# A recommendation tower on one core: one-hot rows of 568 columns, later transposes, and b2 by one float32r product

## The chip, the cores and the metric

The kernel runs on one core of a Trainium2 chip. The metric is the device time of one execution in microseconds; the profile adds one execution recorded by the hardware profiler, whose span from the first to the last instruction is slightly shorter than its own time.

## The reference

There are 512 samples. Each has 26 ids into 26 tables of 128-wide float32 rows (tables of 1,000 to 125,000 rows) and 128 dense features. The 27 vectors of a sample are multiplied with each other, and the 351 products above the diagonal stand between two copies of the dense features as the input of a small MLP:

```python
e = stack([tbl_0[ids[:, 0]], ..., tbl_25[ids[:, 25]]], axis=1)      # 512 x 26 x 128
combined = concatenate([dense[:, None, :], e], axis=1)              # 512 x 27 x 128
inter = einsum('bfd,bgd->bfg', combined, combined)[:, iu, ju]       # 351 pairs
h = concatenate([dense, inter, dense], axis=1)                      # 512 x 607
h = maximum(h @ W_top1 + b_top1, 0)                                 # 607 -> 512
h = maximum(h @ W_top2 + b_top2, 0)                                 # 512 -> 256
y = h @ W_top3                                                      # 256 -> 1
```

## The kernel before

The batch is four tiles of 128 samples. All vectors are wanted transposed, with the feature dimension on the partitions, in one tile `et` (27 features, padded to 32, for each of the 512 samples).

Twelve of the small tables (`ONEHOT`, at most 1,024 rows) are looked up by products. The ids of a table lie on all partitions (`ids_bc`, 512 columns). VectorE compares them with the row number of each partition, once for each of 8 chunks of 128 table rows, into one of 8 slots of `onehot` (L560): 96 one-hots in all, `("oh", x)` in both engines' orders. TensorE multiplies each with a chunk of the table, twice, since the table is split in a rounded float32r part `tab_hi` (ScalarE, L500, 24 halves) and the rest `tab_lo` (VectorE, a subtraction, L547, 24 of them, `("split", h)`). The two products (L403 and L405) add up in PSUM, banks 6 and 7 in turn; when the 8 chunks of a table are through, a copy puts the result into `et` (`("copy", i)`, L506 on ScalarE, L590 on VectorE). TensorE may begin table i only when copy i-2 is out, since the bank is the same; the code waits for the first i-1 copies. VectorE writes one-hot x only when chunk x-8 is done (`chunk_done`).

The other 14 tables are gathered: GpSimd issues 56 indirect DMAs (L371), 14 for each tile of samples, each 128 rows, in 16 groups of 4, 4, 3 and 3 features. So group 3 ends with gather 14, group 7 with gather 28, group 9 with gather 36 and group 10 with gather 39. There are 10 slots for groups. TensorE transposes a group against the identity (`("group", g)`, L415) into bank 4 when its DMAs are in, and ScalarE or VectorE copies it to `et` (L515, L594).

Behind the one-hot stage comes the tail. For each of four tiles TensorE computes small grams (`("gram", n, piece)`, L435 for tile 0, two samples at once, L439 for the others), ScalarE or VectorE evacuates them (`evac`, L525, L604), VectorE selects the pairs that are wanted (`select`, L614), TensorE runs the first MLP layer in four blocks (`("mlp1", t, c)`, L456), ScalarE applies bias and ReLU (`relu`, L534), TensorE runs the second layer (`("mlp2", t)`, L473) and VectorE multiplies by W_top3 and sums (L619). `b2` is added by a float32 product of the identity with `b2_bc` (b2 on all partitions) as the first product into the bank (`bias2`, L465).

What sets the order of the work is written by hand: the lists `PE_ORDER`, `ACT_ORDER` and `DVE_ORDER`, each executed in order by its engine; a step that waits holds all steps behind it. GpSimd issues the gathers in order. SyncE's queue issues the ids and tables of the twelve looked-up tables, held back by `onehot_ready` (ids of table i wait for 8(i-3) one-hots) and by `tab_lo_ready`, and behind the ids of table 11 (L305) the rest of W_top1, W_top2, b1, W_top3 and last b2 (L347), all three small ones on `small_in`.

## Time and profile before

| | us |
|---|---|
| median of 3 runs | 119.74 |
| lowest and highest | 118.23, 121.43 |
| the profiled execution's own time | 116.58 |
| its span | 114.8 |
| PE busy in the span | 100.1 |
| VectorE busy | 81.2 |
| GpSimd busy | 69.1 |
| ScalarE busy | 61.7 |

The profiled execution is one run; its own time lies below the three timed ones. Busy times of PE contain overlaps of pipelined instructions, so that a product that is issued every 0.23 us has a duration of 0.40 us; the distance from start to start says more than the duration. The same holds for VectorE, whose next instruction starts before the last one has ended. L numbers are lines of the kernel.

### The profile page before, as it was taken

The page shows a single profiled execution, that of the slowest core. Times are in us where ns is not written, and L with a number is a line of the kernel's source. Part 1 is how long each engine was busy: PE and PEld are TensorE (multiplying, and loading weights), DVE is VectorE, ACT ScalarE, POOL GpSimd, SP SyncE. Part 2 cuts the span into 40 slices and gives each one's busy share as a digit, 9 for nine tenths or more (in the row PEclk, how much of TensorE's full clock was granted, in tenths as well). Part 3 has the DMA queues.
Part 4 walks back from the last instruction along what each step waited for, and adds up shares of the span by engine and source line. Part 5 has one row for each costly group of instructions (what it writes and reads, how often), then busy time and mean ns, then how long its engine had stood idle before and what let it go on. Part 6 is the DMA issues. An engine that isn't in the chain of part 4 may idle for free.

```text
span 114.8 us, 3369 instructions
## 1 busy us (share of the span) xinstructions
PE 100.1 (87%) x1374; PEld 85.1 (74%) x1374; DVE 81.2 (71%) x206; ACT 61.7 (54%) x116; POOL 69.1 (60%) x64
## 2 busy tenths in 40 slices
PE   4946999967069999999999989769999999999991
PEld 4935888753057888886888779569988998987990
DVE  4399999999806999999999614868701896098001
ACT  7944697858022795886356031978632840293220
POOL 3778788887777777778788777777774000000000
PEclk9999999999967999999999999999999999999999
DMA  1699997976867189799211121232122000000000
GB/s 47 214 392 388 398 339 201 316 286 118 318 216 267 59 286 282 236 336 222 69 30 46 26 70 47 51 71 53 47 64 56 9 0 6 0 6 6 0 0 1
DMA packets 7135, 16.00 MB, mean 139 GB/s; under 512 B 1872, under 2 KB 2128, under 8 KB 7120
## 3 DMA queue, kind: packets, MB, share of 16 engines
q1 hardware_dynamic: 5328, 12.12, 31.2%
q0 software_dynamic: 1792, 3.67, 11.4%
q8 instruction: 11, 0.18, 0.7%
q14 instruction: 4, 0.03, 0.1%
HBM read 15.78 MB, written 0.00 MB: 138 GB/s over the span
## 4 chain that ended last, share of the span: by engine, by line
PE 41%; POOL 31%; issue 10%; DMA 7%; ACT 5%; DVE 3%; DVEq 0%
POOL gathered L371 31%; PE acc L456 15%; DMA gathered<-in_tbl,ids_i 5%; PE acc L439 5%; ACT g_sb L525 5%; PE acc L405 5%; PE acc L403 5%; PE acc L473 5%; PE acc L435 4%; PE acc L415 3%; DVE g_sb L614 2%; DMA ids_i<-in_ids 2%; DVE et L590 1%; PE acc L465 1%; DVE acc L619 0%
## 5 line engine op out<-in xcount | busy, mean ns | idle before, releaser
L371 POOL DMA_INDIRECT gathered<-in_tbl,ids_i x56 | 68.1, 1215 | 18.1 <-issue 16.8
L560 DVE TENSOR_SCALAR onehot<-ids_bc,rowid 128x512 fp32r<-128x512 int32 x96 | 40.3, 485 | 5.2 <-PE acc L405 3.4
L403 PE MATMUL acc<-onehot,tab_hi 128*128 128x512 f32 x96 | 39.4, 411 | 3.0 <-DVE tab_lo L547 2.6
L405 PE MATMUL acc<-onehot,tab_lo 128*128 128x512 f32 x96 | 38.3, 399 | 0.0
L403 PEld LDWEIGHTS acc<-onehot,tab_hi 128*128 128x128 f32 x96 | 18.6, 194 | 7.4 <-DVE tab_lo L547 2.9
L405 PEld LDWEIGHTS acc<-onehot,tab_lo 128*128 128x128 f32 x96 | 18.6, 194 | 3.6
L515 ACT ACTIVATE et<-acc 128x512 f32<-128x512 f32 (+1 forms) x13 | 13.4, 1028 | 10.5 <-PE acc L415 10.4
L525 ACT ACTIVATE g_sb<-acc 27x128 f32<-27x128 f32 x48 | 12.9, 268 | 9.4 <-PE acc L435 4.4
L506 ACT ACTIVATE et<-acc 128x512 f32<-128x512 f32 x11 | 12.6, 1142 | 9.7 <-PE acc L405 9.7
L500 ACT ACTIVATE tab_hi<-raw 128x512 fp32r<-128x512 f32 x24 | 14.7, 641 | 5.5 <-DMA raw<-in_oh_tables 3.7
L456 PE MATMUL acc<-g_sb,w_sb 128*128 128x128 f32 x128 | 16.9, 275 | 0.0
L547 DVE TENSOR_TENSOR tab_lo<-raw,tab_hi 128x512 fp32r<-128x512 f32 x24 | 15.6, 683 | 1.0 <-ACT tab_hi L500 0.9
L614 DVE COPY_PREDICATED g_sb<-in_ring,acc 27x128 f32<-27x128 int32 x48 | 14.2, 296 | 2.6 <-ACT g_sb L525 1.6
L456 PEld LDWEIGHTS acc<-g_sb,w_sb 128*128 128x128 f32 x128 | 15.6, 192 | 0.0
L415 PE MATMUL acc<-ident,gathered 128*128 128x128 f32 x56 | 9.2, 283 | 5.3 <-DMA gathered<-in_tbl,ids_i 5.3
L534 ACT ACTIVATE h1t_sb<-acc,b_sb 128x128 f32<-128x128 f32 x16 | 5.7, 365 | 13.0 <-PE acc L456 12.9
L415 PEld LDWEIGHTS acc<-ident,gathered 128*128 128x128 f32 x56 | 6.7, 143 | 7.6 <-issue 6.5
L439 PE MATMUL acc<-et 128*32 128x27 f32 x768 | 9.8, 195 | 0.9 <-issue 0.7
L439 PEld LDWEIGHTS acc<-et 128*32 128x32 f32 x768 | 8.3, 110 | 3.0 <-issue 2.0
L619 DVE SCALAR_TENSOR_TENSOR acc<-acc,w_bc 128x256 f32<-128x256 f32 x4 | 1.7, 432 | 12.1 <-PE acc L473 12.1
L604 DVE COPY g_sb<-acc 27x128 f32<-27x128 f32 x16 | 4.6, 286 | 4.7 <-PE acc L439 3.8
L473 PE MATMUL acc<-w_sb,h1t_sb 128*128 128x256 f32 x32 | 7.7, 382 | 0.0
(28 smaller groups left out, 54.3 us busy)
## 6 DMA issues: line engine op xcount, KB each, us to landing
raw<-in_oh_tables SPq DMA_DIRECT2D x12, 512.0 KB, 5.5
ids_bc<-in_ids_t SPq DMA_DIRECT2D x12, 256.0 KB, 4.4
w_sb<-in_w1g SPq DMA_DIRECT2D x4, 256.0 KB, 5.5
gathered<-in_tbl,ids_i POOLq DMA_INDIRECT x56, 4.2
w_sb<-in_w SPq DMA_DIRECT2D x1, 512.0 KB, 6.0
dense<-in_dense_t SPq DMA_DIRECT2D x1, 256.0 KB, 6.0
w_sb<-in_w1d SPq DMA_DIRECT2D x1, 256.0 KB, 4.7
raw<-in_w1d SPq DMA_DIRECT2D x1, 256.0 KB, 4.9
```

Source lines behind the costliest of these rows:

```text
L371: pool.indirect_dma_start(out=gathered[:, g % GATHER_SLOTS, a * DIM:(a + 1) * DIM], out_offset=None, in_=tables[s], in_offset=bass.Indirec ...
L403: nc.tensor.matmul(oh_bank(i), tab_hi[:, h % TAB_SLOTS, cc * DIM:(cc + 1) * DIM], rows, start=(c == 0), stop=False)
L405: last = nc.tensor.matmul(oh_bank(i), tab_lo[:, h % TAB_SLOTS, cc * DIM:(cc + 1) * DIM], rows, start=False, stop=(c == CHUNKS - 1))
L415: last = nc.tensor.transpose(bank(4)[:, a * P:(a + 1) * P], gathered[:, g % GATHER_SLOTS, a * DIM:(a + 1) * DIM], ident[:, :])
L439: last = nc.tensor.matmul(gram_dst(n, s, j), e, e[:, 0:F], start=True, stop=True)
L456: last = nc.tensor.matmul(h1_bank(c), w1_sb[:, k, c * P:(c + 1) * P], x, start=(n == 0), stop=(n == KT))
L473: last = nc.tensor.matmul(h2_ps, h1t_sb[:, t % 2, c, :], w2_sb[:, c, :], start=False, stop=(c == BLOCKS - 1))
L500: nc.scalar.activation(tab_hi[:, h % TAB_SLOTS, :], raw[:, raw_slot(i), half * HALF:(half + 1) * HALF], ACT.Copy)\
L525: last = nc.scalar.activation(g_block(n, s, q), gram_block(n, s, SPAN + KT * q), ACT.Copy)
L547: nc.vector.tensor_tensor(tab_lo[:, h % TAB_SLOTS, :], raw[:, raw_slot(i), half * HALF:(half + 1) * HALF], f32(tab_hi[:, h % TAB_SLOTS, :] ...
L560: nc.vector.tensor_scalar(onehot[:, x % OH_SLOTS, :], ids_bc[:, i % IDS_SLOTS, :], rowid[:, c:c + 1], None, ALU.is_equal).then_inc(onehot_ ...
L614: last = nc.vector.copy_predicated(g_block(n, s, q), mask, gram_block(n, s, KT * q))
```

## The change

There are three parts.

- `ids_bc` and `onehot` get 568 columns instead of 512, and VectorE compares all 568 each time. The 56 more columns of ids are set to zero once (`pads`). The DMAs still write 512 columns and TensorE still reads 512.
- The three orders are rewritten. In TensorE's, the groups 0 to 8 stand 3 to 9 chunks later, group 9 stands ahead of chunk 90 instead of behind chunk 95, group 10 ahead of the first gram instead of inside it, and the tail's steps are shuffled. Some steps change engine: copy 11 goes to ScalarE, the copies of groups 9 and 14 to VectorE and of groups 10 and 15 to ScalarE, and evacuations of tiles 0 and 3 change too. VectorE's one-hots and subtractions come in another interleaving: before one-hot 63 stand 19 subtractions instead of 16.
- `b2` is split in a rounded part (`b2_hi`, a copy on ScalarE that stands ahead of copy 8 and waits for `small_in`) and a rest on the upper 64 partitions (`b2_lo` on VectorE). A matrix `b2_rows` with ones in rows 0 and 64 (three memsets on VectorE ahead of the first one-hot) adds them in one float32r product at the start of each `mlp2`, which waits there for `y_ready`. The last step of VectorE writes its products to SBUF (`y_terms`) instead of PSUM.

Helpers for halved one-hot copies (`HALVED = 0`, `half_chunk`, `COPIES`) come in too, but no order calls them.

```diff
+OH_WIDE = OH_COLS + 56
...
-EVAC_BY = ["AAAV", "AAAA", "VAVA", "VAAA"]
-
-GROUP_BY = "AAAAAAAAAAVAVAAV"
-ONEHOT_BY = "AAAAAAAAAAAV"
+EVAC_BY = ["AAVA", "AAAA", "VAVA", "AVVA"]
+
+GROUP_BY = "AAAAAAAAAVAAVAVA"
...
 PE_ORDER = [
-    ("group", 0), ("oh", 9), ("oh", 10), ("oh", 11), ("oh", 12), ("oh", 13), ("oh", 14), ("oh", 15), ("oh", 16),
-    ("oh", 17), ("oh", 18), ("oh", 19), ("group", 1), ("oh", 20), ("oh", 21), ("oh", 22), ("oh", 23), ("oh", 24),
-    ("oh", 25), ("oh", 26), ("group", 2), ("oh", 27), ("oh", 28), ("oh", 29), ("oh", 30), ("oh", 31), ("oh", 32),
-    ("oh", 33), ("group", 3), ("oh", 34), ("oh", 35), ("oh", 36), ("oh", 37), ("oh", 38), ("oh", 39), ("oh", 40),
-    ("oh", 41), ("oh", 42), ("oh", 43), ("oh", 44), ("group", 4), ("oh", 45), ("oh", 46), ("oh", 47), ("oh", 48),
-    ("oh", 49), ("oh", 50), ("oh", 51), ("oh", 52), ("oh", 53), ("oh", 54), ("oh", 55), ("group", 5), ("oh", 56),
...
-    ("oh", 90), ("oh", 91), ("oh", 92), ("oh", 93), ("oh", 94), ("oh", 95), ("group", 9), ("bias2", 0),
-    ("gram", 0, 0), ("gram", 0, 1), ("gram", 0, 2), ("gram", 0, 3), ("gram", 0, 4), ("group", 10), ("gram", 0, 5),
-    ("gram", 0, 6), ("gram", 0, 7), ("gram", 1, 0), ("gram", 1, 1), ("gram", 1, 2), ("group", 11), ("gram", 1, 3),
-    ("gram", 1, 4), ("gram", 1, 5), ("gram", 1, 6), ("gram", 1, 7), ("mlp1", 0, 0), ("mlp1", 0, 1), ("group", 12),
-    ("gram", 2, 0), ("mlp1", 0, 2), ("gram", 2, 1), ("gram", 2, 2), ("mlp1", 0, 3), ("gram", 2, 3), ("mlp1", 1, 0),
-    ("group", 13), ("gram", 2, 4), ("gram", 2, 5), ("mlp2", 0), ("gram", 2, 6), ("gram", 2, 7), ("group", 14),
-    ("mlp1", 1, 1), ("mlp1", 1, 2), ("mlp1", 1, 3), ("bias2", 1), ("group", 15), ("mlp2", 1), ("gram", 3, 0),
-    ("gram", 3, 1), ("gram", 3, 2), ("mlp1", 2, 0), ("mlp1", 2, 1), ("gram", 3, 3), ("gram", 3, 4), ("gram", 3, 5),
...
+    ("oh", 9), ("oh", 10), ("oh", 11), ("oh", 12), ("oh", 13), ("oh", 14), ("oh", 15), ("oh", 16), ("oh", 17),
+    ("group", 0), ("oh", 18), ("oh", 19), ("oh", 20), ("oh", 21), ("oh", 22), ("oh", 23), ("oh", 24), ("oh", 25),
+    ("oh", 26), ("oh", 27), ("group", 1), ("oh", 28), ("oh", 29), ("oh", 30), ("oh", 31), ("oh", 32), ("group", 2),
+    ("oh", 33), ("oh", 34), ("oh", 35), ("oh", 36), ("oh", 37), ("oh", 38), ("oh", 39), ("oh", 40), ("group", 3),
+    ("oh", 41), ("oh", 42), ("oh", 43), ("oh", 44), ("oh", 45), ("oh", 46), ("oh", 47), ("oh", 48), ("oh", 49),
+    ("oh", 50), ("oh", 51), ("group", 4), ("oh", 52), ("oh", 53), ("oh", 54), ("oh", 55), ("oh", 56), ("oh", 57),
...
+    ("oh", 74), ("oh", 75), ("group", 7), ("oh", 76), ("oh", 77), ("oh", 78), ("oh", 79), ("oh", 80), ("oh", 81),
+    ("oh", 82), ("oh", 83), ("oh", 84), ("oh", 85), ("oh", 86), ("group", 8), ("oh", 87), ("oh", 88), ("oh", 89),
+    ("group", 9), ("oh", 90), ("oh", 91), ("oh", 92), ("oh", 93), ("oh", 94), ("oh", 95), ("group", 10),
+    ("gram", 0, 0), ("gram", 0, 1), ("gram", 0, 2), ("gram", 0, 3), ("group", 11), ("gram", 0, 4), ("gram", 0, 5),
+    ("gram", 0, 6), ("gram", 0, 7), ("gram", 1, 0), ("gram", 1, 1), ("gram", 1, 2), ("group", 12), ("gram", 1, 3),
+    ("gram", 1, 4), ("gram", 1, 5), ("gram", 1, 6), ("mlp1", 0, 0), ("gram", 1, 7), ("gram", 2, 0), ("group", 13),
+    ("mlp1", 0, 1), ("mlp1", 0, 2), ("gram", 2, 1), ("gram", 2, 2), ("gram", 2, 3), ("group", 14), ("gram", 2, 4),
+    ("mlp1", 0, 3), ("gram", 2, 5), ("gram", 2, 6), ("mlp2", 0), ("gram", 2, 7), ("group", 15), ("mlp1", 1, 0),
+    ("mlp1", 1, 1), ("gram", 3, 0), ("gram", 3, 1), ("gram", 3, 2), ("gram", 3, 3), ("gram", 3, 4), ("mlp1", 1, 2),
+    ("mlp1", 1, 3), ("gram", 3, 5), ("gram", 3, 6), ("gram", 3, 7), ("mlp2", 1), ("mlp1", 2, 0), ("mlp1", 2, 1),
+    ("mlp1", 2, 2), ("mlp1", 2, 3), ("mlp1", 3, 0), ("mlp2", 2), ("mlp1", 3, 1), ("mlp1", 3, 2), ("mlp1", 3, 3),
+    ("mlp2", 3),
...
-        ids_bc = sb("ids_bc", [P, IDS_SLOTS, OH_COLS], i32)
+        ids_bc = sb("ids_bc", [P, IDS_SLOTS, OH_WIDE], i32)
-        onehot = sb("onehot", [P, OH_SLOTS, OH_COLS], f32r)
+        onehot = sb("onehot", [P, OH_SLOTS, OH_WIDE], f32r)
+        y_terms = sb("y_terms", [P, H2])
+        b2_split = sb("b2_split", [P, H2], f32r)
+        b2_rows = sb("b2_rows", [P, P], f32r)
...
-            return bank(5)
+            return bank(5)[:, 0:H2]
...
-                sp.dma_start(ids_bc[:, i % IDS_SLOTS, :], ids_t[i, :].partition_broadcast(P))\
+                sp.dma_start(ids_bc[:, i % IDS_SLOTS, 0:OH_COLS], ids_t[i, :].partition_broadcast(P))\
-                rows = onehot[:, x % OH_SLOTS, :]
+                rows = onehot[:, x % OH_SLOTS, 0:OH_COLS]
...
-            def bias2(t):
-                if t == 0:
-                    pe.wait_ge(small_in, 48)
-                else:
-                    pe.wait_ge(y_ready, t)
-                nc.tensor.matmul(h2_bank()[:, 0:H2], ident[:, :], b2_bc[:, :], start=True, stop=False)
-
             def mlp2(t):
                 if t == 0:
                     pe.wait_ge(w2_in, 16)
-                h2_ps = h2_bank()[:, 0:H2]
+                    pe.wait_ge(b2_rows_ready, 3)
+                    pe.wait_ge(b2_lo_ready, 1)
+                else:
+                    pe.wait_ge(y_ready, t)
+
+                nc.tensor.matmul(h2_bank(), b2_rows[:, :], b2_split[:, :], start=True, stop=False)
+                h2_ps = h2_bank()
                 for c in range(BLOCKS):
                     pe.wait_ge(h1_relu, BLOCKS * t + c + 1)
                     last = nc.tensor.matmul(h2_ps, h1t_sb[:, t % 2, c, :], w2_sb[:, c, :], start=False,
                                             stop=(c == BLOCKS - 1))
...
+            def b2_hi():
+                act.wait_ge(small_in, 48)
+                nc.scalar.activation(b2_split[:, :], b2_bc[:, :], ACT.Copy).then_inc(b2_hi_ready, 1)
...
+                    dve.wait_ge(ids_padded, 1)
                 if x >= OH_SLOTS:
                     dve.wait_ge(chunk_done, x - OH_SLOTS + 1)
                 nc.vector.tensor_scalar(onehot[:, x % OH_SLOTS, :], ids_bc[:, i % IDS_SLOTS, :],
                                         rowid[:, c:c + 1], None, ALU.is_equal).then_inc(onehot_ready, 1)
+
+            def pads():
+
+                nc.vector.memset(ids_bc[:, :, OH_COLS:OH_WIDE], 0).then_inc(ids_padded, 1)
...
+            def b2_rows_set():
+
+                nc.vector.memset(f32(b2_rows[:, :]), 0.0).then_inc(b2_rows_ready, 1)
+                dve.wait_ge(b2_rows_ready, 1)
+                nc.vector.memset(f32(b2_rows[0:1, :]), 1.0).then_inc(b2_rows_ready, 1)
+                nc.vector.memset(f32(b2_rows[P // 2:P // 2 + 1, :]), 1.0).then_inc(b2_rows_ready, 1)
+
+            def b2_lo():
+                dve.wait_ge(b2_hi_ready, 1)
+                nc.vector.tensor_tensor(b2_split[P // 2:P, :], b2_bc[P // 2:P, :], f32(b2_split[P // 2:P, :]),
+                                        ALU.subtract).then_inc(b2_lo_ready, 1)
+
             def mlp2(t):
                 dve.wait_ge(h2_ready, t + 1)
-                nc.vector.scalar_tensor_tensor(out=h2_bank()[:, H2:2 * H2], in0=h2_bank()[:, 0:H2], scalar=0.0,
+                nc.vector.scalar_tensor_tensor(out=y_terms[:, :], in0=h2_bank(), scalar=0.0,
                                                in1=w3_bc[:, :], op0=ALU.max, op1=ALU.mult, accum_out=y[:, t:t + 1])\
                   .then_inc(y_ready, 1)
...```

In ScalarE's order the steps around `b2_hi` are now:

```python
("split", 22), ("group", 6), ("b2_hi",), ("copy", 8), ("split", 23), ("group", 7), ("copy", 9), ("group", 8),
("copy", 10), ("copy", 11), ("group", 10), ("group", 11), ("evac", 0, 0), ("evac", 0, 1), ("evac", 0, 3),
```

## Rows read from the trace of the kernel before

**Rows 1.** The page, the chain that ended last: shares by engine.
```profile
PE 41%; POOL 31%; issue 10%; DMA 7%; ACT 5%; DVE 3%; DVEq 0%
```

**Rows 2.** Stretches: us, busy (x) PE PEld DVE ACT POOL, PEclk, DMA, GB/s.
```profile
32.50:36.00 3.50, 3.50 (x10) 2.90 (x11) 0.93 (x2) 1.48 (x2) 2.76 (x3) 0.51 0.84 314
...
76.70:93.20 16.50, 16.45 (x357) 15.04 (x358) 8.91 (x29) 10.56 (x33) 8.49 (x9) 1.00 0.17 43
```

**Rows 3.** Waits: who waits <- releaser: us in total, times, longest.
```profile
PE acc L415 <- DMA gathered<-in_tbl,ids_i: 5.3, 3, 4.2
```

**Rows 4.** Timeline, PE: start us, us, instruction [idle before <-releaser].
```profile
27.91 0.40 PE L405 MATMUL acc<-onehot,tab_lo 128*128 128x512 f32 x1
...
32.49 0.79 PE L415 MATMUL acc<-ident,gathered 128*128 128x128 f32 x3 [4.19 <-DMA gathered<-in_tbl,ids_i]
...
53.42 0.52 PE L415 MATMUL acc<-ident,gathered 128*128 128x128 f32 x3 [0.18 <-DMA gathered<-in_tbl,ids_i]
```

**Rows 5.** Groups by shape, busy us, mean ns, idle before <-releasers.
```profile
L371 POOL DMA_INDIRECT gathered<-in_tbl,ids_i x56 | 68.1, 1215 | 18.1 <-issue 16.8 <-DMA ids_i<-in_ids 1.3
...
L560 DVE TENSOR_SCALAR onehot<-ids_bc,rowid 128x512 fp32r<-128x512 int32 x96 | 40.3, 485 | 5.2 <-PE acc L405 3.4 <-DMA ids_bc<-in_ids_t 1.8
...
L506 ACT ACTIVATE et<-acc 128x512 f32<-128x512 f32 x11 | 12.6, 1142 | 9.7 <-PE acc L405 9.7
```

**Rows 6.** Timeline of VectorE in the one-hot stage.
```profile
5.62 3.25 DVE L560 TENSOR_SCALAR onehot<-ids_bc,rowid 128x512 fp32r<-128x512 int32 x8 [1.76 <-DMA ids_bc<-in_ids_t]
...
20.71 2.48 DVE L547 TENSOR_TENSOR tab_lo<-raw,tab_hi 128x512 fp32r<-128x512 f32 x4
...
36.36 4.04 DVE L560 TENSOR_SCALAR onehot<-ids_bc,rowid 128x512 fp32r<-128x512 int32 x10
...
63.77 0.69 DVE L585 TENSOR_TENSOR w_sb<-w_sb,raw 128x512 f32<-128x512 f32 x1
```

**Rows 7.** Timeline of GpSimd: gathers 12, 22, 28 and 41 of 56.
```profile
20.42 3.69 POOL L371 DMA_INDIRECT gathered<-in_tbl,ids_i  x1 [0.30 <-issue]
...
37.66 1.28 POOL L371 DMA_INDIRECT gathered<-in_tbl,ids_i  x1 [0.30 <-issue]
...
47.05 1.01 POOL L371 DMA_INDIRECT gathered<-in_tbl,ids_i  x1 [0.30 <-issue]
...
68.07 0.94 POOL L371 DMA_INDIRECT gathered<-in_tbl,ids_i  x1 [0.30 <-issue]
```

**Rows 8.** Timeline of VectorE from 47.3 to 47.5 us.
```profile
46.99 0.95 DVE L560 TENSOR_SCALAR onehot<-ids_bc,rowid 128x512 fp32r<-128x512 int32 x2
```

**Rows 9.** The gathered tile: its DMAs from issue to landing.
```profile
DMA to landing us min/median/max: 2.4/4.2/6.2
```

**Rows 10.** Timeline of PE, start of the tail.
```profile
66.69 2.54 PE L435 MATMUL acc<-et 128*64 128x54 f32 x80 [0.45 <-DVE et L590]
...
76.72 0.46 PE L456 MATMUL acc<-dense,w_sb 128*128 128x128 f32 x2 [0.69 <-DVE g_sb L614]
```

**Rows 11.** The chain in order of time: start us, us, what.
```profile
54.17 0.23 PE acc L405
...
65.14 0.25 PE acc L405
...
69.24 0.48 PE acc L415 x3
...
110.25 0.43 PE acc L465 x2
```

**Rows 12.** Timeline of SyncE: table 11's ids, then b2.
```profile
45.95 0.33 SPq L305 DMA_DIRECT2D ids_bc<-in_ids_t  x1
...
48.90 0.64 SPq L347 DMA_DIRECT2D b_bc<-in_b  x1
```

**Rows 13.** The b_bc tile (b2): its DMA from issue to landing.
```profile
DMA to landing us min/median/max: 6.9/6.9/6.9
```

102 lines of the change are left out of this document (69 added, 33 removed), and 33 rows, old and new, of tables (DVE_ORDER, PE_ORDER).

## The prediction

> **What bounds the kernel now.** I read the chain of waits first: 31% of the span is GpSimd's issue of indirect gathers, and 41% TensorE [rows 1]. Then the stages: from 9.5 to 65.4 us PE multiplies one-hot rows with tables, from 65.4 us on it does grams and the MLP and is nearly gapless: 16.45 of 16.5 us busy between 76.7 and 93.2 [rows 2]. So in the tail every TensorE microsecond counts; in the one-hot stage it is open who sets the pace.
>
> There PE stands still for gathers in three places, 5.3 us in all [rows 3]; the largest is group 3, at 32.49 instead of some 28.1 us, after which the granted clock is 0.51 for about 3.5 us, so that ten operations fill a stretch that needs about 2.3 us at full clock [rows 2, 4]. VectorE is the other candidate. Ten one-hots that run back to back take 4.04 us with 0.48 for the last, a pitch of (4.04-0.48)/9 = 0.396 us; four subtractions take 2.48, with the same tail of 0.08 a pitch of 0.60 [rows 5, 6]. 96 x 0.396 + 24 x 0.60 = 52.4 us, from 5.62 us on: 58.0. It ends at 63.77 [rows 6], so 5.7 us are waits, most of them made by PE's own waits, as one-hot slots come free late. Per chunk (one of 96: a one-hot, two products) VectorE needs 52.4/96 = 0.546 us, PE 2 x 0.227 and ten groups at about 0.5 among 96, 0.505 [rows 11]: VectorE is what is left if PE's waits go. PE's last one-hot product ended at 65.39 [rows 11].
>
> GpSimd's rows hold the point of the change. A gather alone takes 0.94 us and 0.30 to the next: a cycle of 1.245 [rows 7]. In a run of one-hots it takes 1.28, a cycle of 1.58, which is four one-hot pitches (4 x 0.396 = 1.584) [rows 6, 7]. Three would be 1.188, too short for 1.245. The gathers are caught in step with VectorE. All 56 lose 68.1 - 56 x 0.94 = 15.5 us [rows 5].
>
> **The parts.** *Width 568.* No row shows how a one-hot's pitch grows with its width, so I bound it: if all of it grew with the columns it would be 0.396 x 568/512 = 0.439, if none 0.396. I take 0.425, two thirds of the way up, since a part of each instruction is fixed. That costs VectorE 96 x 0.029 = 2.8 us (bounds 0 and 4.1), on its path: floor 5.62 + 52.4 + 2.8 = 60.8 us. TensorE still reads 512 columns, so nothing is added there.
>
> The gain is GpSimd's: three pitches are now 3 x 0.425 = 1.275, longer than 1.245, and a gather can run in step with three, 1.275 in place of 1.584. Pitches from 0.415 up allow it. From the first one-hot to the 39th gather some 25 gathers run in pure one-hot stretches: 25 x 0.31 = 7.7 us earlier. The subtractions hold gathers too: one took 3.69 us beside four of them [rows 6, 7]; the new order has pairs mostly, I count nothing for it. The 39th gather (the last of group 10, TensorE's 69.2 us now) is then in near 61.5 to 62 us.
>
> *Pads, b2_rows, b2_hi, b2_lo.* Four small memsets ahead of the first one-hot, of 224 columns and three of 128; the nearest row is the 512-column one-hot, 0.48 us [rows 5], so at most 1.9 us, more likely half of it. VectorE idles 1.76 us there until 5.62 [rows 6], so nothing; without that idle time 1 us. b2_lo, a subtraction behind dense_sum, lies under the 1.1 us in which PE waits for the last copy: nothing; uncovered 0.7 us.
>
> *Later transposes.* Groups 0 to 8 move 3 to 9 chunks later (group 3 from after chunk 33 to after 40, group 7 from 71 to 75). A chunk takes VectorE (0.425 x 4 + 0.60)/4 = 0.575 us, so group 3 comes near 5.6 + 41 x 0.575 + 1 = 30.2 us, group 7 near 50.3. They were in at 32.4 and 53.3 [rows 4]; with gathers 2 to 3 and 5 us earlier they are in at 29.5 to 30.5 and 48.5. Issue to landing is 2.4 to 6.2 us [rows 9]. No step of 4.2 us is left, and so no half clock: PE's 5.3 + about 1.2 us go. What is late next is VectorE: 60.8 plus about 0.7 of waits for tab_hi and slots, and PE half a chunk to one behind: 62.2 us for the one-hots' end, were it not for b2_hi. A PE wait under 1 us is absorbed, as PE needs 0.505 us per chunk and VectorE 0.575.
>
> *b2_hi.* It waits in ScalarE's order for b2, SP's last load, and copy 8 is queued behind it, and chunk 80 in PE's order waits for copy 8 (two banks in turn). Now b2 is issued at 48.90, 2.95 us behind the ids of table 11, which wait for one-hot 63, and lands 6.9 us later, at 55.8 [rows 12, 13]. In the new order one-hot 63 has 19 subtractions ahead of it: 5.62 + 64 x 0.425 + 19 x 0.60 + 0.7 = 44.9; b2 is issued near 47.9 and in near 54.4 (some 6.5 us; 52 if a quieter queue takes 4 us). Chunk 80's one-hot stands at 5.62 + 81 x 0.425 + 21 x 0.60 + 0.7 = 53.4. ScalarE: 54.4 + 0.5 for b2_hi (estimate, half of a 512-column copy) + 1.14 for copy 8 [rows 5] = 56.0; PE idles some 2.5 us, then is the slower one: 56.0 + 16 x 0.454 + two groups 1.1, with 0.1 for the wait = 64.5. VectorE is 8 slots ahead and doesn't feel it. If b2 is in by 52, the end is 62.2. I take the rows' landing: one-hots end at 64.5, not 65.4: **-0.9 us** (bounds -3.2 and +0.3, b2 as late as now).
>
> *Copy 11 to ScalarE, group 9 to VectorE, group 10 before the first gram.* The gram began 1.3 us behind the one-hots, for a copy on VectorE [rows 10]; on ScalarE it is 1.14 us [rows 5]: 1.4, so +0.1. Group 10's three transposes, 0.48 us [rows 11], fall under it: -0.48. The order then waits for group 10's gather, which it didn't before. The first MLP product starts 10.0 us behind the first gram [rows 10], the time of that gram, its evacuations and selections; these are as many, with the third instead of the fourth evacuation on VectorE, and as much gram work lies beneath: 0, bounds -1 and +1.
>
> *b2.* It was two PE operations, 0.43 us [rows 11], four times; the first was covered. A float32r product of 512 columns is one operation, issued every 0.23 [rows 11]; for 256, bounds 0.11 and 0.23, I take 0.12. Three times 0.43 less four times 0.12: **-0.8 us**. Each product now waits for y where mlp2 starts, and y is in by then: VectorE's 0.43 us stands long before, except for mlp2(2), where VectorE finishes all selections of tile 3 first; but mlp1(3, 0) ahead of it needs the same selections. Scratch in SBUF instead of PSUM: 0.
>
> Sum: -0.9 + 0.1 - 0.5 - 0.8 = **-2.1 us**, from a profiled execution of 116.58 (span 114.8) to 114.5; without b2_hi's wait -4.4, 112.2. The median shown is 119.74, 3.2 above it; carried over, 117.6 and 115.3. I say **117.2**, as some of that excess will be gather waits that go.
>
> **Does the step of three hold?** Here I chose. At 0.396 each gather starts 0.11 us after a one-hot's start (37.66 against 36.36 + 3 x 0.396 = 37.55) and waits that one-hot out. The lengthening moves this to 0.11 - 0.03 = 0.08. One gather started 0.06 after a one-hot (47.05 against 46.99) and took only 1.01: it got in first, the one-hots' gap there being 0.46 [rows 7, 8]. So 0.06 gets in and 0.11 doesn't; 0.08 lies between. If it gets in, cycles are 1.275; if not, it waits for a longer one-hot and needs four pitches, 1.70. What tips it for me is the plain count, 1.275 against 1.245, and that phases move with every subtraction.
>
> A rule speaks against the change. A gather beside one-hots takes 1.28 us and alone 0.94 [rows 7]. The Trainium skill (SBUF — State Buffer, "Who interferes with whom") says that VectorE and GpSimd share a port pair as an exclusive lock, held for a whole instruction; by that a longer one-hot blocks longer, and the sum would be the second rival's. By the same section subtractions with two SBUF inputs hinder only GpSimd's reads; the 3.69 us gather beside four of them shows that this is no small thing here.
>
> **Rivals.** *A: the gathers keep their present pace* (wider one-hots give nothing). For it: the caught rhythm is one of several phases, and subtractions break it. Group 9's gathers, in by 65 us (its transposes ran without a wait behind the last chunk), now stand ahead of chunk 90: 65 + 0.5 + 6 x 0.454 = 68.2, then group 10 in at 69.2; the gram starts at 69.7 instead of 66.7: +3.0, less 0.5 + 0.8 (b2_hi's wait lies beneath): +1.7 us, **121.4**. *B: slower, four longer pitches.* Place: group 9 and 10 in PE's order ahead of the gram. A cycle of 1.70 and 0.1 for subtractions puts 31 to 32 gathers, not 36, into the stage; the 36th is in near 68 us, chunks 90 to 95 end near 71.3, the gram starts at 72.8: +6.1 - 1.3 = +4.8 us, **124.5**. It decides from a cycle of about 1.5 on, where group 10 is in later than at 67.7 and the gram starts behind 68, at which all gain is gone. Against it: the early start in [rows 8]. *C: b2 is in early or ScalarE's wait is absorbed*, and VectorE alone sets the stage: **115.3**. For it: b2's load is small and its 6.9 us were spent behind others. Against it: the same loads stand ahead of it.
>
> **Numbers.** Forecast 0.40, its own range 116 to 118.6. C 0.22, A 0.15, B 0.18, others (under 113.5 by more recovered waits, or a cause not named here) 0.05. The range 113.5 to 122 takes in A and C and leaves out B. What this kernel's measurement can tell from no change is about 2%: faster is below 117.3, slower above 122.1. Faster: C, half of the forecast and a little, 0.45; same 0.35; slower 0.20.
>
> **What would show it.** Pitch of one-hots 0.425 and their duration near 0.51. Gathers inside long runs of one-hots: 0.97 us right, 1.28 rival A, 1.40 rival B. No wait on gathers over 1 us in the one-hot stage and a clock of 1.00 in it; dense_sum near 61.5, the first gram near 65.9 (C: 63.6); copy 8 right behind b2_hi near 55 us and a PE wait of about 2.5 us for it ahead of chunk 80; the last gather issued near 80, not 86.8. b2's instructions 4, not 8. It would be wrong if group 9 or 10 is what PE waits for before the first gram.

## The result, and the profile after

The changed kernel takes **125.1 us** in the median (124.06 to 126.22, 4 runs), the kernel before 118.98 beside it (117.58 to 121.43). The ratio is 1.058, with an interval of 1.043 to 1.073: it is slower, by 6 us. (The medians here are of all runs, while the ratios and their intervals compare only the runs of each kernel that lie within 1.5% of its fastest.) I had said 117.2, with a range up to 122.0. The profiled execution took 126.22 us with a span of 124.4, against 116.58 and 114.8 before: 9.6 us more span.

Three positions on TensorE say where the 9.6 us lie. This is the timeline of TensorE after the change, in the columns of [rows 4]: the transposes of groups 4, 9 and 10, the first gram, groups 11 and 12, and the first MLP product.

```profile
45.51 1.09 PE L459 MATMUL acc<-ident,gathered 128*128 128x128 f32 x4 [7.89 <-DMA gathered<-in_tbl,ids_i]
...
70.91 0.63 PE L459 MATMUL acc<-ident,gathered 128*128 128x128 f32 x4 [1.57 <-DMA gathered<-in_tbl,ids_i]
...
74.69 0.52 PE L459 MATMUL acc<-ident,gathered 128*128 128x128 f32 x3 [0.37 <-DMA gathered<-in_tbl,ids_i]
75.66 2.08 PE L479 MATMUL acc<-et 128*64 128x54 f32 x64 [0.44 <-ACT et L553]
79.12 0.52 PE L459 MATMUL acc<-ident,gathered 128*128 128x128 f32 x3 [1.39 <-DMA gathered<-in_tbl,ids_i]
...
84.88 0.63 PE L459 MATMUL acc<-ident,gathered 128*128 128x128 f32 x4 [1.76 <-DMA gathered<-in_tbl,ids_i]
...
87.24 0.46 PE L500 MATMUL acc<-dense,w_sb 128*128 128x128 f32 x2
```

The first gram starts at 75.66 instead of 66.69 us [rows 10]: +9.0. From there to the first MLP product it is 11.6 us instead of 10.0 [rows 10]: +1.6. From that to the end of the span it is 37.2 us instead of 38.1: -0.9. Together 9.6 us (9.7 with the rounding). So all of the loss lies ahead of the first MLP product, and what follows got a little shorter.

TensorE stands still for gathers. These are its waits, in the columns of [rows 3], where 5.3 us stood:

```profile
PE acc L459 <- DMA gathered<-in_tbl,ids_i: 14.8, 6, 7.9
```

The longest of them, 7.9 us ahead of group 4, holds the other engines too: VectorE has filled its eight one-hot slots and stands still for 5.9 us. And it costs clock, as the windows of TensorE show (start and end, length, busy and instructions, granted clock, DMA share, GB/s):

```profile
9.50:43.00 33.50, 26.60 (x118) 1.00 0.79 268
43.00:50.00 7.00, 4.49 (x14) 0.53 0.36 119
50.00:76.00 26.00, 21.79 (x113) 1.00 0.37 106
```

After an idle stretch of 7.9 us the clock was 0.53 over these 7 us, near the lower level of 1.2 GHz, and matmuls that were issued every 0.23 us are issued every 0.43. Before, the idle stretch was 4.2 us and the same followed [rows 2, 4].

So the question goes to GpSimd. The chain that ended last after the change, shares by engine as in [rows 1]:

```profile
POOL 51%; PE 29%; issue 12%; DMA 4%; POOLq 1%; DVE 0%; DVEq 0%
```

The groups of gathers and of one-hots after the change, in the columns of [rows 5]:

```profile
L396 POOL DMA_INDIRECT gathered<-in_tbl,ids_i x56 | 74.8, 1336 | 18.1 <-issue 16.8
L612 DVE TENSOR_SCALAR onehot<-ids_bc,rowid 128x568 fp32r<-128x568 int32 x96 | 43.0, 510 | 8.4 <-PE acc L430 7.4
```

GpSimd has gone from 31% of the chain to 51%. Before, the chain left GpSimd behind gather 28, issued at 47.05 us. Now it stays there until the last gather of group 12, the 46th of the 56, and goes to TensorE only at 84.88 us, just ahead of the first MLP product. In the order of time:

```profile
81.03 3.72 DMA gathered<-in_tbl,ids_i
84.88 0.63 PE acc L459 x4
```

The 56 gathers take 74.8 us instead of 68.1, 6.7 us more, where I had expected fewer; the 39th is issued at 72.1 us instead of 65.6. But the mean of 1336 ns is a mixture. The timeline of GpSimd between 24 and 56 us shows of what:

```profile
24.02 2.60 POOL L396 DMA_INDIRECT gathered<-in_tbl,ids_i  x1 [0.30 <-issue]
26.93 9.40 POOL L396 DMA_INDIRECT gathered<-in_tbl,ids_i  x1 [0.30 <-issue]
...
38.52 3.18 POOL L396 DMA_INDIRECT gathered<-in_tbl,ids_i  x1 [0.30 <-issue]
42.01 0.94 POOL L396 DMA_INDIRECT gathered<-in_tbl,ids_i  x1 [0.30 <-issue]
...
52.20 1.40 POOL L396 DMA_INDIRECT gathered<-in_tbl,ids_i  x1 [0.30 <-issue]
53.91 1.38 POOL L396 DMA_INDIRECT gathered<-in_tbl,ids_i  x1 [0.31 <-issue]
```

And VectorE in the same stretch:

```profile
26.42 1.27 DVE L598 TENSOR_TENSOR tab_lo<-raw,tab_hi 128x512 fp32r<-128x512 f32 x2
27.63 8.57 DVE L612 TENSOR_SCALAR onehot<-ids_bc,rowid 128x568 fp32r<-128x568 int32 x20
36.13 1.27 DVE L598 TENSOR_TENSOR tab_lo<-raw,tab_hi 128x512 fp32r<-128x512 f32 x2
...
38.96 2.62 DVE L612 TENSOR_SCALAR onehot<-ids_bc,rowid 128x568 fp32r<-128x568 int32 x6
47.49 1.37 DVE L612 TENSOR_SCALAR onehot<-ids_bc,rowid 128x568 fp32r<-128x568 int32 x2 [5.91 <-PE acc L430]
...
50.84 5.61 DVE L612 TENSOR_SCALAR onehot<-ids_bc,rowid 128x568 fp32r<-128x568 int32 x13
```

One gather takes **9.40 us**. It begins at 26.93, beside two subtractions and shortly ahead of 20 one-hots without anything between them, and ends at 36.33, 0.2 us behind the start of the first subtraction that follows them. VectorE stands still from 41.6 to 47.5 us, and the gathers between 42.0 and 49.2 us take 0.94; in the run of 13 that follows (the first 13 of the 15 one-hots 63 to 77) some take 1.40 and 1.38, a cycle of 1.70, which is four pitches of 0.425. The gathers over 1.9 us are four now (2.44, 2.60, 9.40, 3.18), which is 13.9 us above 4 x 0.94; before there were three (2.39, 3.69, 2.48), 5.7 us above 3 x 0.94. The difference, 8.1 us, is more than the whole 6.7: the undisturbed gathers during VectorE's long stop gave a part back.

### The profile page after: what moved, and what is told of

Read it like the earlier page. It is cut to its first block, busy times and chain, and to the rows that moved or that the text cites. A ratio compares the mean times of both kernels' runs of the same rounds, so it can differ in the third digit from the quotient of the medians.

```text
span 124.4 us, 3370 instructions
## 1 busy us (share of the span) xinstructions
PE 100.3 (81%) x1370; PEld 84.5 (68%) x1370; DVE 85.1 (68%) x214; ACT 61.6 (50%) x114; POOL 75.8 (61%) x64
## 4 chain that ended last, share of the span: by engine, by line
POOL 51%; PE 29%; issue 12%; DMA 4%; POOLq 1%; DVE 0%; DVEq 0%
POOL gathered L396 51%; PE acc L500 15%; PE acc L483 7%; PE acc L516 6%; DMA gathered<-in_tbl,ids_i 3%; PE acc L459 2%; DMA ids_i<-in_ids 1%; POOLq L168 1%; PE acc L512 1%; DVE y_terms L691 0%; DVEq L168 0%
## 5 line engine op out<-in xcount | busy, mean ns | idle before, releaser
L396 POOL DMA_INDIRECT gathered<-in_tbl,ids_i x56 | 74.8, 1336 | 18.1 <-issue 16.8
L612 DVE TENSOR_SCALAR onehot<-ids_bc,rowid 128x568 fp32r<-128x568 int32 x96 | 43.0, 510 | 8.4 <-PE acc L430 7.4
L430 PE MATMUL acc<-onehot,tab_lo 128*128 128x512 f32 x96 | 38.7, 403 | 0.0
L459 PE MATMUL acc<-ident,gathered 128*128 128x128 f32 x56 | 9.5, 290 | 14.8 <-DMA gathered<-in_tbl,ids_i 14.8
L430 PEld LDWEIGHTS acc<-onehot,tab_lo 128*128 128x128 f32 x96 | 18.7, 195 | 3.7
L553 ACT ACTIVATE et<-acc 128x512 f32<-128x512 f32 x12 | 13.4, 1119 | 13.8 <-PE acc L430 13.8
L562 ACT ACTIVATE et<-acc 128x384 f32<-128x384 f32 (+1 forms) x13 | 12.9, 991 | 14.9 <-PE acc L459 14.9
L459 PEld LDWEIGHTS acc<-ident,gathered 128*128 128x128 f32 x56 | 6.6, 146 | 17.9 <-issue 17.0
L500 PE MATMUL acc<-g_sb,w_sb 128*128 128x128 f32 x128 | 16.9, 275 | 0.0
L500 PEld LDWEIGHTS acc<-g_sb,w_sb 128*128 128x128 f32 x128 | 15.6, 192 | 0.0
L598 DVE TENSOR_TENSOR tab_lo<-raw,tab_hi 128x512 fp32r<-128x512 f32 x24 | 15.5, 679 | 0.0
L572 ACT ACTIVATE g_sb<-acc 27x128 f32<-27x128 f32 x44 | 11.8, 268 | 5.5 <-PE acc L483 3.9
L585 ACT ACTIVATE h1t_sb<-acc,b_sb 128x128 f32<-128x128 f32 x16 | 5.7, 366 | 14.9 <-PE acc L500 14.9
L664 DVE COPY g_sb<-acc 27x128 f32<-27x128 f32 x20 | 5.7, 286 | 9.9 <-PE acc L479 8.0
L691 DVE SCALAR_TENSOR_TENSOR y_terms<-acc,w_bc 128x256 f32<-128x256 f32 x4 | 1.7, 425 | 9.3 <-PE acc L516 9.3
```

The source lines that it names most:

```text
L396: pool.indirect_dma_start(out=gathered[:, g % GATHER_SLOTS, a * DIM:(a + 1) * DIM], out_offset=None, in_=tables[s], in_offset=bass.Indirec ...
L430: last = nc.tensor.matmul(oh_bank(i), tab_lo[:, h % TAB_SLOTS, cc * DIM:(cc + 1) * DIM], rows, start=False, stop=(c == CHUNKS - 1))
L459: last = nc.tensor.transpose(bank(4)[:, a * P:(a + 1) * P], gathered[:, g % GATHER_SLOTS, a * DIM:(a + 1) * DIM], ident[:, :])
L500: last = nc.tensor.matmul(h1_bank(c), w1_sb[:, k, c * P:(c + 1) * P], x, start=(n == 0), stop=(n == KT))
L553: nc.scalar.activation(et_onehot(1 + i)[:, half_cols(half)], half_bank(i, half), ACT.Copy).then_inc(oh_copied["A"], 1)
L598: nc.vector.tensor_tensor(tab_lo[:, h % TAB_SLOTS, :], raw[:, raw_slot(i), half * HALF:(half + 1) * HALF], f32(tab_hi[:, h % TAB_SLOTS, :] ...
```

## The experiments

Three theories stood against each other; the expectations name them in their own way, here they are told by what they say. **The width**: at a pitch of 0.425 us a gather that just fitted no longer does, and is shut out. **The length of the runs**: a gather that misses a gap once stays out until the run of one-hots ends, at any width, and the new order has longer runs. **The new places** of groups 9 and 10 and b2's wait do it, and the gathers only show it. "Run" has two senses here: besides an execution of a kernel, a run is a row of one-hots without another VectorE step between them. The orders give runs of 8, 3, 6, 10, 3, 2, 7, 4, 13, 12, 8, 5, 8, 4, 3 before and 8, 11, 6, 2, 2, 4, 20, 1, 9, 15, 6, 3, 5, 4 after. In brackets stands the kernel before in the same comparison, its median and its lowest and highest.

### One part at a time

The width alone, in the kernel before:

```diff
+OH_WIDE = OH_COLS + 56
+ids_bc, onehot: OH_WIDE columns; ("pads",) ahead of ("ring",)
```

> The kernel before with 568 columns in ids_bc and onehot (pads set once), all orders and b2 as before. Theory 1 (lockout): one-hots at a pitch of 0.425 us shut GpSimd out for whole runs, as with the 9.4 us gather beside twenty one-hots after the change. Then this alone is slower than before, 123 to 127 us, with at least one gather over 5 us and PE waiting for it. Theory 2 (orders): the width costs VectorE 2.8 us at most and the slowdown is the new orders' (groups 9 and 10 ahead of the gram, copy 8 behind b2): 118 to 121 us, no gather over 4 us.

120.62 us (118.54 to 121.48) [119.31, 116.65 to 124.51]. The gathers' sum is 72.0 us, the 39th is issued at 68.9, and six of the long ones are between 2.0 and 2.7 us, one 3.4. The width slows the gathers here, but no gather is held for 9 us. The time is what the second of the two expectations said.

Everything but the width:

```diff
-OH_WIDE = OH_COLS + 56
+OH_WIDE = OH_COLS + 0
```

> The changed kernel with the one-hots back at 512 columns and no pads; new orders and b2 stay. Theory 1: no gather is shut out for longer than beside a chain of subtractions, PE's 7.9 us wait for group 4 is gone, and the time is that of before or less, 114 to 120 us. Theory 2: it stays near 124 us, because groups 9 and 10 are waited for before the gram and copy 8 waits for b2.

121.44 us (119.32 to 122.80) [119.31, 116.65 to 124.51]. In its trace the gather beside the run of 20 takes 6.83 us at 512 columns too, which the width can't have done. Neither expectation held, neither no hold nor 124 us.

This trace also separates two parts of the 9.6 us, since its 39th and 46th gathers are issued at 65.5 and 74.4 us, as in the kernel before (65.6 and 74.3). Its timeline of TensorE, the first gram, group 12 and the first MLP product:

```profile
68.96 2.08 PE L479 MATMUL acc<-et 128*64 128x54 f32 x64 [0.26 <-ACT et L553]
...
78.28 0.63 PE L459 MATMUL acc<-ident,gathered 128*128 128x128 f32 x4 [1.73 <-DMA gathered<-in_tbl,ids_i]
...
80.64 0.46 PE L500 MATMUL acc<-dense,w_sb 128*128 128x128 f32 x2
```

With gathers no later than before, the first gram starts 2.3 us later and the first MLP product 3.9 us later, and the span is 117.5 us, 2.7 more than before. The new order has group 12's transposes ahead of the first MLP product, where the old one had them behind the second. In the changed kernel the 46th gather is issued 6.6 us later still (81.0), and its first MLP product comes 6.6 us later (87.24), its span is 6.9 us longer. So by these three profiled executions about 7 of the 9.6 us are late gathers, and about 3 are what the new orders cost with the last gathers on time, above all TensorE's waits for groups 9 to 12 in their new places (0.8, 0.5, 1.5 and 1.7 us). By the medians the changed kernel at 512 columns is 2.1 us above the kernel before beside it, and at 568 columns it was 6.1 above: the width has a share too, and the shares of the three parts alone don't add up to the whole.

The b2 part alone, with `b2_hi` behind copy 10:

```diff
+    ("copy", 10), ("b2_hi",),          # ScalarE
+    ("copy", 11), ("b2_lo",),          # VectorE
-    nc.tensor.matmul(h2_bank()[:, 0:H2], ident[:, :], b2_bc[:, :], start=True, stop=False)
+    nc.tensor.matmul(h2_bank(), b2_rows[:, :], b2_split[:, :], start=True, stop=False)
```

> The kernel before with b2 alone changed: split on ScalarE behind copy 10, rest on VectorE behind copy 11, one float32r product at the start of each mlp2, memsets ahead of the first one-hot. The prediction's term: 0.8 us less, since the tail is PE's (three times 0.43 less four times 0.12); if the tail waits elsewhere, 0. In either theory of the slowdown it is not slower than before by more than 0.5 us.

116.73 us (115.28 to 119.16) [119.31]. It is no loss, as expected. Its difference of 2.6 us is larger than the 0.8 I had priced, but lies within the spread of the kernel before. One gather took 6.24 us in its profiled execution, with VectorE's order untouched: such stops are not the new order's own.

VectorE's order of one-hots and subtractions alone was put into the kernel before, and the old one into the changed kernel:

```diff
 # kernel before                             # changed kernel
+... ("split", 12), ("oh", 33) to ("oh", 52), ("split", 13) ...
                                             +... ("split", 3), ("oh", 8), ("oh", 9), ("oh", 10), ("split", 4) ...
```

> The kernel before with the changed kernel's interleaving of one-hots and subtractions on VectorE (its longest unbroken run of one-hots is 20, before it was 13); all else as before, 512 columns. Theory 1: slower than before by 1 to 4 us, with a gather held 5 us or more in the run of 20 in the profile if the chance falls so. Theory 2 (PE's order or b2's wait slows the changed kernel): the time of before.

> The changed kernel, 568 columns and all, with the old interleaving of one-hots and subtractions on VectorE (longest run 13). Theory 1: the 7.9 us wait of PE for group 4 is gone or under 4 us, and 118 to 122 us. Theory 2: 124 to 126 us as now.

The kernel before with the new order: **122.97 us** (121.00 to 124.16) [118.96, 114.87 to 123.55]. The medians lie 4 us apart with nothing changed but the order of VectorE, though two of the seven runs of the kernel before, 122.62 and 123.55, reach into the other's range. GpSimd's timeline of it:

```profile
30.69 6.83 POOL L351 DMA_INDIRECT gathered<-in_tbl,ids_i  x1 [0.30 <-issue]
```

And VectorE's:

```profile
29.39 8.01 DVE L540 TENSOR_SCALAR onehot<-ids_bc,rowid 128x512 fp32r<-128x512 int32 x20
...
51.61 6.37 DVE L540 TENSOR_SCALAR onehot<-ids_bc,rowid 128x512 fp32r<-128x512 int32 x15
```

The gather that misses its gap at 30.7 is released at 37.5, 0.1 us behind the end of the 20 one-hots. The run of 15 held none for long. The changed kernel with the old order is no better: 127.38 us (126.08 to 129.21), above what either expectation said, with stops of 5.40, 4.37 and 3.38 us and 13.6 us of TensorE's waits. So the run of 20 is one place where it happens, not the only one. The profiled executions stand in a row by when the 39th gather is issued: 65.6 us and a time of 116.6 (before), 65.5 and 119.3 (changed at 512), 66.5 and 119.2 (b2), 68.9 and 121.0 (width), 69.9 and 122.5 (new VectorE order), 72.1 and 126.2 (changed), 73.7 and 126.6 (changed with the old VectorE order). The time rises with the gathers' lateness, but for the first two, which lie 2.7 us apart at the same gathers. What holds the gathers needed its own measurement.

### The gathers and the one-hots by themselves

Three kernels compute nothing of the reference: VectorE makes blocks of one-hots, with pauses (chains of single memsets) between the blocks, and GpSimd issues gathers all the time. The first goes through widths, 28 one-hots to a block.

```diff
+for width in (512, 520, ..., 576, 592, 608, 640): 5 pauses, 28 one-hots of that width
```

> Not the reference's computation: only 132 gathers on GpSimd beside 11 blocks of 28 one-hots on VectorE of 512, 520, 528, 544, 552, 560, 568, 576, 592, 608 and 640 columns, each behind five memsets of 512 columns (waited for one by one); no matmuls, output zero. Theory 1: the gathers' cycle jumps with the pitch; at 512 it is 1.58 us, at 568 either one gather is held for most of a block (over 5 us) or the cycle is four pitches, 1.70. A simple reading of three pitches in 1.245 us would give 1.27 to 1.30 at 544 to 576 columns. If gathers are not held by width but by what precedes, all widths give the same cycle but for the pitch.

The second breaks blocks of 568 columns after every fifth one-hot by something else, and the third has 12 blocks of 30, at 512 and 568 in turn.

```diff
+if brk and x and x % 5 == 0: a memset of 1 or 128 columns, a subtraction of 512, or a wait for the last one-hot
```

> Not the reference's computation: 128 gathers on GpSimd beside ten blocks of 30 one-hots of 568 columns on VectorE, no matmuls. Behind every fifth one-hot stands: nothing, a memset of 1 column, a subtraction of 512 columns, nothing, a wait for the last one-hot to finish, a memset of 128 columns, and again memset 1, subtraction, wait, memset 128. Theory 1 (held until the run ends): in blocks without a break one gather may be held for 5 to 12 us, until the block ends; with breaks none is held over 5 x 0.43 + 1.2 = 3.3 us, or only where the break leaves no gap (the 1-column memset, perhaps). If holds are ended by something else than a break in the run, they last as long with breaks as without.

> Not the reference's computation: 150 gathers beside twelve blocks of 30 one-hots, 512 and 568 columns in turn, nothing else. It counts how often a gather is shut out until the block's end at either width. Theory 1a: the width matters (568 leaves the phase nearer to the edge): holds in most of the six blocks of 568 and in 1 or 2 of those of 512. Theory 1b: it is chance at any width: about 2 or 3 of six at both.

The third: in **all 12 blocks**, six of each width, the third or fourth gather is shut out until the block ends, for 8.0 to 10.3 us. The chances of a hold that I had written down for the two widths were both off, since at both it happened every time. It is no rate for other kernels: all six blocks of 568 columns held a gather for the same 10.32 us, and five of the six of 512 for 9.59, so the gathers met the blocks in nearly the same phase each time. GpSimd's timeline beside a block of 568 columns and one of 512:

```profile
87.25 1.05 POOL L144 DMA_INDIRECT gathered<-in_tbl,ids_i  x1 [0.30 <-issue]
...
90.31 10.32 POOL L144 DMA_INDIRECT gathered<-in_tbl,ids_i  x1 [0.30 <-issue]
...
106.33 1.28 POOL L144 DMA_INDIRECT gathered<-in_tbl,ids_i  x1 [0.30 <-issue]
107.91 8.01 POOL L144 DMA_INDIRECT gathered<-in_tbl,ids_i  x1 [0.30 <-issue]
116.22 0.94 POOL L144 DMA_INDIRECT gathered<-in_tbl,ids_i  x1 [0.30 <-issue]
```

VectorE's timeline, the same two blocks:

```profile
87.66 12.84 DVE L185 TENSOR_SCALAR onehot<-ids_bc,rowid 128x568 fp32r<-128x568 int32 x30
...
103.83 11.97 DVE L185 TENSOR_SCALAR onehot<-ids_bc,rowid 128x512 fp32r<-128x512 int32 x30
```

Both held gathers end about 0.1 us behind the block (90.31 + 10.32 = 100.63 against 100.50; 115.92 against 115.80). So 568 columns are not needed for a hold: 512 are caught as well. In the first kernel the picture by width was mixed: blocks of 512, of 528 to 552 and of 576 columns ran at four pitches all through, 520, 560 and 568 had holds of 7.3, 6.0 and 6.1 us, and 592 one of 2.8. That the same width is caught in one series of blocks and not in another points to the phase in which a gather meets the run. In the first blocks of the two kernels, both of 512 columns, a gather began 2.61 us behind the block's start in one (11.94 against 9.33) and took 1.28 us, and 2.56 us behind it in the other (11.93 against 9.37) and took 9.59. The same kernel answers the question on which I had chosen, **the step of three**. At 608 columns gathers run at 1.07 us, three pitches of 0.458, five times over, and then fall back to 1.48, four pitches of 0.445; at 640 columns, a pitch of 0.471, they stay with three (GpSimd's timeline of that kernel):

```profile
150.94 1.07 POOL L144 DMA_INDIRECT gathered<-in_tbl,ids_i  x1 [0.30 <-issue]
152.31 1.07 POOL L144 DMA_INDIRECT gathered<-in_tbl,ids_i  x1 [0.30 <-issue]
153.69 1.48 POOL L144 DMA_INDIRECT gathered<-in_tbl,ids_i  x1 [0.30 <-issue]
...
165.73 1.10 POOL L144 DMA_INDIRECT gathered<-in_tbl,ids_i  x1 [0.30 <-issue]
```

(The pitches are the cycles divided by three or four.) At every width up to 592 no steady three was seen. The shortest cycle in step with three one-hots was 1.375 us (1.07 + 0.30), 0.13 more than a gather's 1.245 alone.

The second kernel: two unbroken blocks held a gather for 5.2 and 10.32 us. In blocks broken by a memset of 1 column, of 128, or by a wait for the last one-hot, no gather that had begun beside them took over 1.36 us, but for the 1.40 that also stands at the start of unbroken ones; broken by subtractions of 512 columns, holds of 2.0 to 3.3 us stayed. GpSimd's timeline beside the 1-column memsets:

```profile
117.30 1.36 POOL L144 DMA_INDIRECT gathered<-in_tbl,ids_i  x1 [0.30 <-issue]
118.97 1.03 POOL L144 DMA_INDIRECT gathered<-in_tbl,ids_i  x1 [0.31 <-issue]
120.31 1.24 POOL L144 DMA_INDIRECT gathered<-in_tbl,ids_i  x1 [0.30 <-issue]
```

And VectorE's:

```profile
116.13 0.06 DVE L176 MEMSET small<- 128x1 f32 x1
116.53 2.44 DVE L185 TENSOR_SCALAR onehot<-ids_bc,rowid 128x568 fp32r<-128x568 int32 x5
118.49 0.06 DVE L176 MEMSET small<- 128x1 f32 x1
```

With each memset what waits is released, and it costs VectorE some 0.13 us (a block of 30 takes 13.5 us with five of them, 12.84 without).

### Breaking the runs in the kernel

A step on VectorE that does nothing but set one column of an unused tile:

```diff
+            def brk(n):
+                nc.vector.memset(brk_cols[:, n:n + 1], 0.0)
```

First behind every fifth one-hot of a run (10 or 11 of them): in the changed kernel, in the kernel before, in the kernel before with the b2 part, and in the changed kernel at 512 columns.

> The changed kernel with eleven memsets of one column on VectorE, one behind every fifth one-hot of a run (ends a run for GpSimd, about 0.13 us each, 1.4 us in all). Theory 1 (a gather that missed its gap in a run stays shut out until the run ends): no gather over 2.7 us but beside subtractions, the 39th gather issued near 64 to 67 instead of 72.1 us, PE's wait for group 4 under 2 us, 117 to 121 us. Theory 2 (the new PE order and b2's wait): 124 to 127 us.

> The kernel before with the same memsets (ten). Theory 1: the runs that are slowest now, by holds, come down, so the median falls by 1 to 3 us and the spread of the runs shrinks. Theory 2: 1.3 us slower, or the same.

> The kernel before with b2 alone changed (as measured before) and the ten memsets. Theory 1: the two gains add, 114 to 116 us, faster than both kernels. If the memsets give nothing, as b2 alone, 116.7 us or more.

> The changed kernel with one-hots at 512 columns and the eleven memsets. Against the one with 568 columns and memsets it tells what the width costs when nothing is shut out: VectorE's 96 x 0.029 = 2.8 us at most, so 114 to 118 us. If the width helped GpSimd, it would be the slower of the two.

| kernel | median (lowest to highest) | against the kernel before [118.08] |
|---|---|---|
| changed, breaks | 119.59 (118.39 to 120.05) | 1.015, 1.007 to 1.024 |
| before, breaks | 117.79 (116.03 to 120.99) | 0.992, 0.981 to 1.003 |
| before with b2, breaks | 116.50 (115.04 to 118.21) | 0.983, 0.973 to 0.993 |
| changed at 512, breaks | 117.13 (116.26 to 118.95) | 0.994, 0.983 to 1.004 |

The changed kernel goes from 1.058 to 1.015 by eleven memsets. The kernel before gains nothing that can be told, where 1 to 3 us were expected: its two longest gathers, 3.28 and 3.59 us, begin at 12.7 and 20.7 us, where VectorE starts on two and on four subtractions, and not in long runs. The first and the fourth differ only in the width and its pads: 119.59 against 117.13, so **the width costs 2.5 us** in the time when the long holds are gone. And the fourth is level with the kernel before: what the new places cost at 512 columns above is not seen any more when the 46th gather is issued at 72.0 us instead of 74.4.

Next, `b2_hi` late (behind copy 11, `b2_lo` ahead of group 12), and breaks behind every third one-hot; and in the changed kernel breaks in the run of 20 alone.

```diff
-    ("group", 6), ("b2_hi",), ("copy", 8),
+    ("group", 6), ("copy", 8), ... ("copy", 11), ("b2_hi",),
```

> The changed kernel at 512 columns with eleven memsets, and b2_hi moved behind copy 11 on ScalarE, b2_lo behind the first gram's selections. In the run without this move ScalarE waited 3.7 us for b2 ahead of copy 8. The prediction's term for that wait was 2.3 us (one-hots' end at 64.5 instead of 62.2). If it holds: 114.8 to 115.5. If ScalarE's wait lies beside other waits (gathers are as late): 117.1 as without the move.

> The same with a memset behind every third one-hot of a run, 22 in all. VectorE pays 11 x 0.13 = 1.4 us more. If gathers still lose by missed gaps within runs of five, they come earlier and it is as fast or faster, 114 to 116 us; if VectorE is what bounds the stage, it is 1 us slower.

> The old orders with b2 changed and a memset behind every third one-hot of a run (22). As above: 115 to 117 us, 116.5 with every fifth.

> The changed kernel, 568 columns, with only three memsets, all in the run of twenty one-hots (33 to 52) in which a gather was held for 9.4 us. Theory 1: that one hold is most of the slowdown: 9.4 us becomes at most 3.3, PE's wait for group 4 falls from 7.9 us to under 3, and the time to 119 to 122 us, near the 119.6 of all eleven memsets. If the hold is only one of many equal causes: 123 us or more.

All beside [122.54, 116.81 to 124.35]; six of its seven runs took 122.05 us or more here, against medians of 118 to 119.3 elsewhere, so no gain is read from that median. Changed at 512, b2 late: 119.91 (118.78 to 120.08). The same with breaks behind every third: 116.48 (114.33 to 117.30). Kernel before with b2 and breaks behind every third: **114.91** (114.21 to 116.18), the fastest, each of its runs below each of the kernel before beside it, and 10 us below the changed kernel's 125.1 in its own comparison. I can't tell from the first whether b2's later place helps: its counterpart, at 117.13, ran in another comparison, and it was not faster than that, nor at the 114.8 to 115.5 that the term would have given. In its trace the 46th gather is issued at 74.7 us instead of 72.0, so the gathers differ as well as b2's place.

The last, with only three breaks, all in the run of 20, took 123.08 us (122.93 to 127.16), where 119 to 122 were expected if that one hold was most of the loss. Its profiled execution is the longest of the five, 127.16 us. GpSimd's timeline:

```profile
33.50 1.24 POOL L378 DMA_INDIRECT gathered<-in_tbl,ids_i  x1 [0.30 <-issue]
...
45.56 6.43 POOL L378 DMA_INDIRECT gathered<-in_tbl,ids_i  x1 [0.30 <-issue]
```

VectorE's, the run beside the second of them:

```profile
46.26 5.61 DVE L594 TENSOR_SCALAR onehot<-ids_bc,rowid 128x568 fp32r<-128x568 int32 x13
```

In the old place gathers take 1.24 us now, and the one that met two subtractions and the five one-hots ahead of the first memset took 3.88. The long hold has **moved**: 6.43 us, into the next run, of 13, which in the changed kernel had let all gathers pass. It ends 0.1 us behind that run. TensorE's waits for gathers are 10.6 us. So the run of 20 is not the only place for a long hold. That holds for this execution; the four shorter ones, at 122.9 to 125.0 us, have no trace.

The last comparison is a pair on one chip: the changed kernel again, and with a break behind every third one-hot and nothing else changed.

> The changed kernel, unchanged, a second time, beside the next. In the run with only the run of twenty broken, the kernel before took 122.5 us and that kernel 123.1, so what the one hold costs could not be read there. Theory 1 (holds are chance, but the new run of twenty invites one each time): again a gather of 5 to 11 us in some run of one-hots, PE waiting 5 us or more for it, 124 to 126 us, 4 to 7% over before. If the 9.4 us hold was a rare event: under 122.

> The changed kernel, 568 columns, with a memset of one column behind every third one-hot of a run (22). Nothing else differs from the run beside it. Theory 1: no gather over 3.5 us, 117 to 119.5 us, 5 to 7 us less than beside it; the rest over the 512-column version is VectorE's 2.8 us. Theory 2 (PE's new order and b2): no more than 1 us less.

The changed kernel: 124.28 us (121.67 to 125.41), 1.040 (1.023 to 1.058) of the kernel before [118.22]; again a gather of 10.26 us beside the 20 one-hots, from 26.24 on. With the memsets: **117.05** (115.44 to 119.48), 7.2 us less. Of its groups, the gathers and the memsets:

```profile
L378 POOL DMA_INDIRECT gathered<-in_tbl,ids_i x56 | 62.1, 1109 | 17.9 <-issue 16.8 <-DMA ids_i<-in_ids 1.2
...
L678 DVE MEMSET brk_cols<- 128x1 f32 x22 | 1.3, 59 | 0.0
```

And of its waits, ScalarE's for b2 and TensorE's for copy 8 behind it:

```profile
ACT b_split L559 <- DMA b_bc<-in_b: 5.1, 1, 5.1
...
PE acc L410 <- ACT et L535: 1.5, 1, 1.5
```

The gathers' sum falls from 74.9 to 62.1 us, none takes over 1.9, the 39th is issued at 59.0 us instead of 72.1, and TensorE waits for no gather at all. Its profiled execution took 115.98 us. This is the state that I had forecast for the change itself, 117.2 us and the 39th gather near 61.5; it takes 22 memsets to get there. From 31.2 to 36.6 us memsets begin every 1.34 us, with three one-hots between them, and a gather of 1.03 us begins 0.05 us behind each: a step of three, but of three one-hots and a memset, 1.34 us instead of 1.275.

## Why the prediction was wrong, step by step

**The step that failed is the gain of *Width 568*, chosen in "Does the step of three hold?"**. I took the gathers' cycle as 1.275 us and gained 7.7 us up to the 39th gather. It is 1.70 where it is in step, and without memsets three pitches were seen only from a pitch of 0.458 on, to stay from 0.471. The 39th gather was issued at 72.1 us, where it was to be in by 61.5 to 62. More than that, I had no case in which a gather stays out for more than one missed gap. The sign of it stood in my rows: 3.69 us from just ahead of four subtractions until 0.9 us behind them [rows 6, 7]. I wrote "I count nothing for it". And the diff showed a run of 20 one-hots where 13 had been the longest.

*What the width costs* held: the pitch is 0.425 us and the duration 0.51, as said, and to the 2.8 us for VectorE stand 2.5 in the time once the holds were broken. *Pads*: VectorE still idles 0.93 us ahead of the first one-hot, so they cost nothing.

*Later transposes* fell with the gathers. TensorE's 5.3 us of waits became 14.8, and the half clock stayed, behind 7.9 us of idle time instead of 4.2. With breaks behind every third one-hot the step holds: no wait on gathers was left.

*b2_hi*: the mechanism was right and its size off. b2 was issued at 54.2 us and took 6.4 to land (6.5 said); ScalarE waited 3.2 us for it, 5.1 and 5.2 with breaks. But TensorE waited for copy 8 not the 2.5 us of the sum, but 1.5 and 1.6 with breaks and nothing in the changed kernel, where all the stage was late. The term was too large by about 1 us.

*Copy 11, group 9, group 10*, set at -0.4: here the late gathers turn into time. Group 9's gather is waited for ahead of chunk 90, 1.6 us, and pushes the last six chunks and copy 11 back, for which the first gram waits last (0.44 us). Group 10's costs 0.37 us, beneath that copy. The first gram is 9.0 us later, of which 6.5 are the lateness of the 39th gather (72.1 for 65.6) and 2.5 the new places, near the 2.3 that the trace at 512 columns shows. I had given this place its own sentence ("then waits for group 10's gather, which it didn't before") and a mark by which I would be wrong, and it was that mark that came, more by group 9 than by group 10. *From the gram to the first MLP product*, set at 0 with bounds of 1 us, it is 1.6 more: groups 11 and 12 are waited for there, 1.4 and 1.8 us, and the forecast had not seen that group 12 had moved ahead of that product. With gathers as early as forecast it would have cost nothing: with 22 memsets the 46th was issued at 68.2 us, and nothing waited for group 12.

*b2*, -0.8: the way was right, and the traces show about half of it. Four instructions instead of eight, and in the chain of waits, in order of time, the first and the last:

```profile
97.18 0.32 PE acc L512
...
120.27 0.12 PE acc L512
```

0.12 us for two of them, as said, 0.3 for the others; together 0.87 instead of 3 x 0.43 [rows 11], a gain of 0.4. From the first MLP product on the kernel is 0.9 us shorter, and this is a part of it.

**Rival B** had the place right, group 9 ahead of the gram, and its price of 124.5 lies near the 125.1, in part by luck: from profiled execution to profiled execution it said +4.8 us, and +9.6 came. Its mechanism, an even cycle of 1.70 us, is only part of it: it occurs, beside holds of 9.4 and 3.2 us. By the Trainium skill (SBUF — State Buffer, "Who interferes with whom") VectorE and GpSimd share a port pair as an exclusive lock; a VectorE instruction in a two-port mode that is first to take it has it for its whole length, and GpSimd gets nothing meanwhile. The gathers in runs agree in that their cycle comes in whole one-hots. Where they differ: by a lock that is freed with each instruction one would expect the gather in at the next gap, and it stayed out for 10.32 / 0.425 = 24 one-hots in the block of 30. Here the measurement decides. I had quoted this rule against the change and gave it 18 in 100, against my own count from two rows (0.06 us gets in, 0.11 doesn't); two single cases were too little to place 0.08 between them.

**What stays open**: why a missed gap stays missed, of which the traces show only begin and end; which runs catch a gather in a given execution (in both profiles of the changed kernel the run of 20 did and the run of 15 did not; with three breaks in the run of 20, the run of 15 did); how much of b2's 2.6 us by itself is real; whether b2_hi's place matters at all; and what TensorE's new order costs alone, as no run has it with nothing else changed.

## What to carry to other kernels

Where GpSimd issues gathers beside VectorE, read the single gathers, not their mean: here one of 9 us among fifty of 1.2 was held for longer than the 6.7 us by which the sum of all the gathers grew, and it shows in VectorE's row as a long run of one instruction. Keep such runs short, or break them with a memset of one column every three to five instructions: 22 of them, at 0.06 to 0.13 us of VectorE's time each, brought 7 us. And before a transpose of gathered rows is moved ahead of work that didn't need it, the gathers' pace must be sure: at the old pace the new orders cost about 3 us of the span, and from there each late gather is paid in full.

## What the runs showed of the hardware that I had not expected

- A gather that misses its gap beside back-to-back one-hots can be held until the run ends: 8.0 to 10.3 us beside 30 of them, in 12 blocks of 12, at 512 and 568 columns.
- A memset of one column (0.06 us, and 0.06 to 0.13 of VectorE's time) lets it in, as do 128 columns and a wait; a subtraction of 512 columns doesn't do so reliably (2.0 to 3.3 us).
- A gather that takes 0.94 us and 0.30 to the next runs in step with three one-hots not from a pitch of 0.415 us on, but at one of 0.458 for some time, and steadily at 0.471; a memset behind every third did it at 0.425.
- With one run broken, the long hold stood beside another (9.40 us at 26.9, then 6.43 us at 45.6).
- The start of a gather against the run, shifted by 0.05 us, went with 1.28 us or 9.59 us (one pair of blocks of 512 columns).
